# Mixture of experts: scatter gated on another counter, six fetched pair batches, later pair additions

**Trace summary.** How to read it: one execution, slowest core, us unless ns; L and a number is a source line. 1 busy time by engine, 2 the same in 40 slices (tenths; PEclk the granted TensorE clock), 3 DMA queues, 4 the chain that set the end, 5 groups by cost and what they waited for, 6 DMA issues and landing times. The chain is left out here.

```text
span 2799.8 us, 53033 instructions
## 1 busy us (share of the span) xinstructions
PE 2445.1 (87%) x16811; PEld 1863.4 (67%) x16811; DVE 2071.3 (74%) x3684; ACT 1672.0 (60%) x3132; POOL 1115.0 (40%) x1338
## 2 busy tenths in 40 slices
PE   8979699999999999556999978888659987999993
PEld 7969454444444444445999977888547766888882
DVE  4545589999999995696888876777665655887875
ACT  3336177778777778433666644444436765777772
POOL 0025003232323223345666633332336664665664
PEclk9989699999999999757999999999879998999997
DMA  3108623333333331451111105000021111777748
GB/s 83 38 9 338 168 40 60 59 59 59 58 54 54 53 56 21 107 195 31 37 37 37 37 19 207 0 0 0 1 81 44 43 44 59 233 249 238 237 152 263
DMA packets 161300, 249.23 MB, mean 89 GB/s; under 512 B 41644, under 2 KB 106901, under 8 KB 154232
## 3 DMA queue, kind: packets, MB, share of 16 engines
q1 hardware_dynamic: 128888, 208.77, 27.7%
q0 software_dynamic: 19712, 38.13, 4.7%
q10 hardware_dynamic: 12544, 0.39, 0.2%
HBM read 155.24 MB, written 93.41 MB: 89 GB/s over the span
## 5 line engine op out<-in xcount | busy, mean ns | idle before, releaser
L1054 ACT ACTIVATE probs<-score 128x748 f32<-128x748 f32 (+1 forms) x768 | 568.2, 793 | 116.4 <-PE score L879 115.1
L983 DVE TENSOR_REDUCE part_max<-to_dve 128x1 f32<-128x512 f32 (+1 forms) x768 | 480.1, 684 | 83.1 <-PE to_dve L860 82.7
L2752 DVE TENSOR_TENSOR m_hid_lo<-m_hid,m_hid_hi 128x512 fp32r<-128x512 f32 x408 | 289.2, 711 | 188.0 <-ACT m_hid_hi L2725 135.6
L860 PE MATMUL to_dve<-k_stack,q_stack 48*128 48x512 f32 (+3 forms) x1536 | 352.0, 368 | 21.8 <-DMA k_stack<-k_parts 21.0
L879 PE MATMUL score<-q_stack,k_stack 49*128 49x374 f32 (+1 forms) x1536 | 317.4, 389 | 3.1 <-ACT probs L1054 1.0
L916 PE MATMUL o_sum<-probs,v_sb 128*17 128x374 f32 (+1 forms) x3072 | 315.6, 483 | 0.1
L879 PEld LDWEIGHTS score<-q_stack,k_stack 49*128 49x128 f32 (+1 forms) x1536 | 161.8, 181 | 225.0 <-ACT probs L1054 199.7
L2648 POOL DMA_INDIRECT e_sums<-m_gated,m_row_in x216 | 213.2, 987 | 163.0 <-DVE m_gated L2770 109.7
L860 PEld LDWEIGHTS to_dve<-k_stack,q_stack 48*128 48x128 f32 (+1 forms) x1536 | 223.0, 187 | 81.4 <-DVE part_max L983 36.7
L781 POOL TENSOR_TENSOR o_rows<-o_raw,inverse 128x384 f32<-128x384 f32 x32 | 26.9, 840 | 590.1 <-DVE inverse L993 590.1
L2725 ACT CAST m_hid_hi<-m_hid 128x512 fp32r<-128x512 f32 x408 | 248.7, 610 | 0.0
(11 more groups left out here) (453 smaller groups left out, 6131.6 us busy)
## 6 DMA issues: line engine op xcount, KB each, us to landing
m_weights<-e_records SPq DMA_DIRECT2D x54, 1028.0 KB
q_stack<-q_parts SPq DMA_DIRECT2D x192, 93.5 KB, 3.2
k_stack<-k_parts SPq DMA_DIRECT2D x192, 93.5 KB, 4.3
e_slots<-blank SPq DMA_DIRECT2D x54, 260.0 KB, 3.7
m_row_in<-e_slots SPq DMA_DIRECT2D x54, 260.0 KB
m_weights<-e_sums SPq DMA_DIRECT2D x16, 640.0 KB
e_records<-l_parts SPq DMA_DIRECT2D x16, 512.0 KB, 3.8
v_rows<-v_out SPq DMA_DIRECT2D x16, 408.0 KB, 6.1
```

What stands on the lines that cost most here:

```text
L860: last = pe.matmul(ring[i % RING][0:ROWS[c], at_col:at_col + keys.stop - keys.start], q_stack[its_slot][rows, j, c * P:c * P + ROWS[c]], k ...
L983: dve.tensor_reduce(part_max[0:ROWS[c], k, j, c, 0:1], ring[i % RING][0:ROWS[c], :], AX.X, ALU.max).then_inc(used, 1)
L1054: act.activation(probs[0:n, s % 2, m, 2 * j:2 * j + 2, :], score[tile][0:n, :, 0:HALF], ACT.Exp).then_inc(tile_used, 1)
L2752: dve.tensor_tensor(hid_lo[:, f % RING, :], hid[:, f % RING, :], hid_hi[:, f % RING, :].bitcast(F32), ALU.subtract).then_inc(lo_done, 1)
```

**Starting point.**

| | before |
|---|---|
| time, median of 3 runs | 2807.71 us (2803.84 to 2809.96) |
| the profiled execution's own time | 2801.5 us |
| its span | 2799.8 us |
| granted TensorE clock, mean | 0.937 |
| PE (TensorE) busy | 2445.1 us, 87% |
| DVE (VectorE) busy | 2071.3 us, 74% |
| ACT (ScalarE) busy | 1672.0 us, 60% |
| POOL (GpSimd) busy | 1115.0 us, 40% |
| HBM read, written | 155.24 MB, 93.41 MB |

**Task.**

```python
def _L1_ffn_ref(x, gate_w, gate_b, sw1, sb1, sw2, sb2, rw1, rb1, rw2, rb2):
    t = x.reshape(-1, d)
    hs = jax.nn.gelu(jnp.einsum('td,nfd->ntf', t, sw1) + sb1[:, None, :], approximate=False)
    shared = jnp.einsum('ntf,ndf->td', hs, sw2) + sb2.sum(axis=0)
    probs = jax.nn.softmax(t @ gate_w.T + gate_b, axis=-1)
    top_v, top_i = jax.lax.top_k(probs, K)                      # K = 2 of E = 8
    cw = jnp.zeros_like(probs).at[jnp.arange(T)[:, None], top_i].add(top_v)
    hr = jax.nn.gelu(jnp.einsum('td,efd->etf', t, rw1) + rb1[:, None, :], approximate=False)
    oe = jnp.einsum('etf,efd->etd', hr, rw2) + rb2[:, None, :]
    routed = jnp.einsum('etd,te->td', oe, cw)
    return (shared + routed).reshape(b, s, d)
...
    h = h + _L1_ffn_ref(_layernorm(h, axis=-1), ...)
```

**Change tried.** The scatter's groups of four wait for `lo_done` where they waited for `hid_used`, at the same 7/8 of their number, and without the cap at block 160. The columns of the second choice are written for the first 84 tiles and for the last 12 apart, each as soon as that part's first scatter has landed; the scatters of both choices count on semaphores of their own for each part. At the end six pair batches are in flight where four were, the two new ones in the space of `row_in`, and VectorE's interleaved pair additions begin at block 398 instead of 394, one after every second block.

```diff
...
     shared_at = {j: m for m, (kind, j) in enumerate(chunks) if kind == "shared"}
     routed_at = {i: m for m, (kind, i) in enumerate(chunks) if kind == "routed"}
     EVAC, BACK, TURN = 1, 4, 4
-    LATE = starts[shared_at[EARLY]] + 10
+    LATE = starts[shared_at[EARLY]] + 14
+    PAIRS = WEIGHTS + 2
 
     def last_of(m):
         return starts[m] + sizes[m] - 1
...
         down = [ps(f"down{k}", [P, BLOCK]) for k in range(2)]
         turned, rounded, split, up_done, gelu_done, hi_done, lo_done, hid_used = (
             sem(s) for s in ("turned", "rounded", "split", "up_done", "gelu_done", "hi_done", "lo_done", "hid_used"))
-        kept, turned_back, returned, scattered, renamed, summed, added = (
-            sem(s) for s in ("kept", "turned_back", "returned", "scattered", "renamed", "summed", "added"))
+        kept, turned_back, returned, renamed, summed, added = (
+            sem(s) for s in ("kept", "turned_back", "returned", "renamed", "summed", "added"))
+        PARTS = [range(0, 7 * N // 8), range(7 * N // 8, N)]
+        scattered = [[sem(f"scattered{k}{x}") for x in range(2)] for k in range(TOP)]
         weights_in = [sem(f"weights_in{k}") for k in range(WEIGHTS)]
         rows_in = [sem(f"rows_in{k}") for k in range(ROWS_IN)]
         sent = [sem(f"sent{k}") for k in range(ROWS_IN)]
-        pair_in = [sem(f"pair_in{k}") for k in range(WEIGHTS)]
+        pair_in = [sem(f"pair_in{k}") for k in range(PAIRS)]
         stored = sem("stored")
 
         def up_weights(m, k, part):
...
 
         def pair_of(b):
 
-            return weights[:, b % WEIGHTS, 0:TILES * TOP * P].bitcast(F32).rearrange("p (c k d) -> p c k d", c=TILES, k=TOP)
+            whole = TILES * TOP * P
+            at = b % PAIRS
+            if at < WEIGHTS:
+                flat = weights[:, at, 0:whole].bitcast(F32)
+            else:
+                flat = row_in[:, :, :, :].rearrange("p r q d -> p (r q d)")[:, (at - WEIGHTS) * whole:(at - WEIGHTS + 1) * whole]
+            return flat.rearrange("p (c k d) -> p c k d", c=TILES, k=TOP)
 
         def down_bias(m):
             kind, i = chunks[m]
...
 
                 for i in range(WEIGHTS):
                     fetch_weights(i)
-                sp.wait_ge(scattered, 16 * TOP * N)
+                for k in range(TOP):
+                    for x, part in enumerate(PARTS):
+                        sp.wait_ge(scattered[k][x], 16 * len(part))
                 for i in range(AHEAD):
                     fetch_rows(i)
                 for i in range(ROUTED):
...
 
                 def fetch_pair(b):
                     first, whole = b * TILES * P * TOP, (TILES - 1) * P * TOP
-                    if b >= WEIGHTS:
-                        sp.wait_ge(added, b - WEIGHTS + 1)
+                    if b >= PAIRS:
+                        sp.wait_ge(added, b - PAIRS + 1)
                     sp.dma_start(pair_of(b)[:, 0:TILES - 1, :, :].rearrange("p c k d -> p c (k d)"),
                                  sums[first:first + whole, :].rearrange("(c p k) d -> p c (k d)", p=P, k=TOP)
-                                 ).then_inc(pair_in[b % WEIGHTS], 16)
+                                 ).then_inc(pair_in[b % PAIRS], 16)
                     sp.dma_start(pair_of(b)[0:LAST, TILES - 1, :, :].rearrange("p k d -> p (k d)"),
                                  sums[first + whole:first + whole + LAST * TOP, :].rearrange("(p k) d -> p (k d)", k=TOP)
-                                 ).then_inc(pair_in[b % WEIGHTS], 16)
+                                 ).then_inc(pair_in[b % PAIRS], 16)
 
                 def store(b):
                     sp.wait_ge(added, b + 1)
...
                 for k in range(ROWS_IN):
                     sp.wait_ge(sent[k], 16 * SUB * len(range(k, ROUTED, ROWS_IN)))
                 sp.wait_ge(kept, routed_at[ROUTED - 1] + 1)
-                for b in range(WEIGHTS):
+                for b in range(PAIRS):
                     fetch_pair(b)
                 for b in range(B):
                     store(b)
-                    if b + WEIGHTS < B:
-                        fetch_pair(b + WEIGHTS)
+                    if b + PAIRS < B:
+                        fetch_pair(b + PAIRS)
                 sp.wait_ge(stored, 32 * B)
 
             @block.gpsimd
             def _(pool):
-                for k in range(TOP):
-                    if k:
-                        pool.wait_ge(scattered, 16 * N * k)
-                        pool.tensor_copy(rows[:, :, P:P + 1], second[:, 0, :].unsqueeze(2)).then_inc(renamed, 1)
-                        pool.tensor_copy(rows[:, :, P + 1:P + 2], second[:, 1, :].unsqueeze(2)).then_inc(renamed, 1)
-                        pool.wait_ge(renamed, 2)
-                    for n in range(N):
-                        top = ROWS[n % TILES]
-                        if n % 4 == 0 and n + N * k:
-                            pool.wait_ge(hid_used, min((n + N * k) * 7 // 8, starts[routed_at[0]] - 2 * TURN))
+                def scatter(k, part):
+                    for n in part:
+                        top, at = ROWS[n % TILES], n + N * k
+                        if n % 4 == 0 and at:
+                            pool.wait_ge(lo_done, at * 7 // 8)
                         pool.indirect_dma_start(out=slots, out_offset=bass.IndirectOffsetOnAxis(
                             ap=places[0:top, k, n:n + 1], axis=0), in_=rows[0:top, n, :], in_offset=None
-                            ).then_inc(scattered, 16)
+                            ).then_inc(scattered[k][part is PARTS[1]], 16)
+
+                for part in PARTS:
+                    scatter(0, part)
+                for x, part in enumerate(PARTS):
+                    of = slice(part[0], part[-1] + 1)
+                    pool.wait_ge(scattered[0][x], 16 * len(part))
+                    pool.tensor_copy(rows[:, of, P:P + 1], second[:, 0, of].unsqueeze(2)).then_inc(renamed, 1)
+                    pool.tensor_copy(rows[:, of, P + 1:P + 2], second[:, 1, of].unsqueeze(2)).then_inc(renamed, 1)
+                    pool.wait_ge(renamed, 2 * x + 2)
+                    scatter(1, part)
                 for i in range(ROUTED):
                     pool.wait_ge(returned, routed_at[i] + 1)
                     for q in range(SUB):
...
                             in_=gated[:, i % 2, q, :], in_offset=None,
                             bounds_check=TOP * N * P - 1, oob_is_err=False).then_inc(sent[i % ROWS_IN], 16)
                 for b in range(B):
-                    pool.wait_ge(pair_in[b % WEIGHTS], 32 * (b // WEIGHTS + 1))
+                    pool.wait_ge(pair_in[b % PAIRS], 32 * (b // PAIRS + 1))
                     pool.wait_ge(returned, shared_at[((b + 1) * TILES - 1) // SUB] + 1)
                     h = g.h[:, b * TILES:(b + 1) * TILES, :]
                     pool.tensor_tensor(h, h, pair_of(b)[:, :, 0, :], ALU.add).then_inc(summed, 1)
```

**Predicted.** The prediction took TensorE to bound the experts' main phase, with the train of batches ending last; 2.6 us at the hand-over plus 5 us at the end gave 2807.7 - 7.6 = 2800.1 us, predicted 2800, range 2791 to 2808.

**Effect.** The kernel needs nearly the same time, 0.26% more.

With the change the kernel took 2815.46 us, median of 17 runs (2806.76 to 2823.96); the kernel before took 2807.83 us, median of 17 (2802.97 to 2812.63). The ratio is 1.0026, 95% interval 1.0017 to 1.0035: slower by some 7.6 us, where 7.6 us less were forecast. The profiled execution after the change took 2823.85 us (span 2822.1), the upper end of its runs, and the one before took 2801.5 us, the lower end of its own. So the two traces show where time goes in an exaggerated form: 22.3 us apart, against 7.6 us between the medians.

A forecast was written before the change was run, and what follows sets the result against it.

The forecast's parts named there:

- that the gate matters only at the scatter's end: Experts' main phase: the change touches it only at the hand-over to the first routed batch (2.6 us) and the end.
- 2.6 us at the hand-over: Hand-over to the first routed batch: the last four scatters, released sooner, end near 2350.0 instead of 2352.6, 2.6 us saved.
- The second column copy, taken as free: Hand-over: column copies in two parts remove a wait of some 2 us that the pacing absorbs anyway, so nothing gained.
- 5 us at the end: End: GpSimd's fifth to twelfth additions come at 3.26 us, not 4.52; of 8.8 us, DMA limits to 7.4, 5 taken.
- The blocked first addition: End: VectorE's 6.59 us wait before its first pair addition goes; TensorE's remaining work ends about 6 us earlier, not last.
- The strongest way to the other side: Deeper fetches crowd the stores, last stores land late, uncapped thresholds let last scatters go later: some 2814 us; slower, chance 0.08.

**Why the prediction was wrong.**

The forecast was 2800 us, 7.6 us less than before; the kernel took 2815.46 us, 0.26% more (interval 0.17% to 0.35%).

**The main cause.** During the 168 early blocks GpSimd's scatters wait in groups at a gate. This gate was moved from a counter of TensorE (down products done) to one of VectorE (low parts split). That alone, in the kernel before, gave 2820.28 us against 2808.38, ratio 1.0047 (1.0028 to 1.0065). With the rest of the change kept and the gate put back it was 2804.45 us, ratio 0.9982 (0.997 to 0.9995). So the gate costs some 12 us, and the rest of the change wins 4 to 5.

| gate of the scatter on | first scatter to first routed turn, us | down products' waits in it, us | TensorE's late signals to ScalarE, us |
|---|---|---|---|
| down products, kernel before | 299.1 | 26.9 | 46.6 |
| down products, rest of the change kept | 300.9 | 27.6 | 45.9 |
| down products, one earlier, rest kept | 293.8 | 24.7 | 43.3 |
| up products (TensorE), rest kept | 297.4 | 27.4 | 43.9 |
| splits, the change itself | 320.2 | 37.1 | 53.7 |
| splits, in the kernel before | 312.8 | 36.4 | 53.5 |
| splits, two later, rest kept | 316.9 | 38.3 | 62.0 |
| splits, at every second scatter, rest kept | 309.7 | 35.0 | 56.2 |
| ScalarE's rounding, rest kept | 305.9 | 33.3 | 53.1 |

The last column adds up, for ScalarE's Gelus that started over 0.3 us after TensorE's product, ScalarE and the buffer were all ready, how late they were. Each row is one profiled execution. No kernel gated by TensorE reaches 301 us, and none of the others is under 305 us. In time, the three gated by TensorE with the rest kept had ratios of 0.995 to 0.9982; the four gated on the splits 1.0016 to 1.0047; the one on the rounding 0.9991.

**The step that failed: that the gate matters only at the scatter's end.** The sum priced the new gate at its last four scatters and took it as neutral over the 168 blocks before. But the gate rules how GpSimd's scatters fall among the blocks, and they are not free: while they go out in a row, TensorE's signals reach the other engines late. With no gate at all the layer moved on by one block in 16.8 us and the kernel took 2988.64 us, ratio 1.0641; ScalarE stood 15.61 us at a time with TensorE's product done. In the changed kernel ScalarE's idle time of this kind that the profile puts down to no engine was 39.0 us in this stage, against 12.9 before (17.1 to 25.2 in the other kernels gated on the splits). TensorE's down products waited 10.2 us more, and in the profiled execution the clock did the rest: the granted clock of the stage, up to the hand-over, was 0.91 where it was 0.97, and 97 matmuls of 512 columns ran at the lower level against 31, which is 13.2 us. That part is not general: with the gate alone the matmuls at the lower level were 50. Both signs were in the trace before: waits of 2 to 3 us that no engine's work ended, and matmuls of 0.63 us behind the longest of them.

**The step that failed: 2.6 us at the hand-over.** It assumed that the last scatters are held by the gate and would be released sooner. TensorE's wait for the first routed rows was 12.91 us after and 12.84 before, and in none of the nine gated kernels under 11.6. After the change GpSimd issued its last 16 scatters with no further gate to wait at; it was behind its thresholds, not at them. It was so before as well: its last twelve scatters, from 2337.37 on, follow one another with 0.30 or 0.31 us between them, so an earlier release had nothing to give. (The 164th split, counted in the trace, starts at 2344.65; the one at 2343.25 is the 163rd.) The second column copy, taken as free, stood in that run with 1 us.

**The term that held, though smaller: 5 us at the end.** From the first pair fetch to the end of the span the traces show 68.2, 69.1 and 68.9 us in the three kernels with four batches and the old additions, and 64.5 to 67.2 in the seven with six batches and the later ones (65.8 in the mean): 2.9 us. The blocked first addition, 6.59 us, is gone as forecast. The stretch from the fifth to the twelfth addition of GpSimd, which was to give the 5 us, took 31.4 to 32.1 us in the three and 26.3 to 29.8 in the seven, 3.6 us less in the mean. But 1.3 us of it went again behind the last addition: from its start to the end of the span there are 8.4 us in each of the three and 9.65 to 9.75 in the seven. Over the whole end the DMA share was 0.88 before and 0.89 after, so the deeper fetches did not fill the engines. All of the change but its gate was worth 0.18% (0.05% to 0.3%), and the interval has room for the 5 us.

**The strongest way to the other side named the wrong place.** It gave 2814 us, close to the measured time, by late stores and by uncapped thresholds; that the number fits is luck. The last stores did come later, but by the 1.3 us above, and the kernel whose thresholds were two splits later and capped at 162 was as slow (ratio 1.0041).

**What stays open.** That the gate's counter is the cause is shown by the runs with that alone moved or put back. How it acts is read from the traces and was tested by none. It is not how early GpSimd is released: two splits later was as slow, one down product earlier was fast. During a run of scatters TensorE's signals come late, while those of ScalarE and VectorE do not (0.06 us at most). So a gate on TensorE's counter holds GpSimd back as well when those signals are stuck: it stood 6 to 13 times, for over 1 us, at a gate whose product was already done. In such a pause of the kernel before ScalarE got its own late signal too, 0.3 us ahead of GpSimd. A gate on the splits or on the rounding opened within 0.31 us, and the run goes on. This fits all nine gated kernels; a kernel with pauses set by hand would be the test. Nor is it shown what delays the signals. The Trainium skill ("SBUF — State Buffer", section "SBUF: two separate sides") says that on the engine side only the port pair shared by VectorE and GpSimd causes contention, and that ScalarE never waits on anyone. The traces do not speak against it: ScalarE's 15.61 us passed before TensorE's signal had come, and its instructions then took 0.69 and 0.61 us as ever.

**What to carry to other kernels.**

A gate that paces background work is part of the schedule of every block that it runs beside: price it over the whole stage, and not by the moment at which its last item goes out. Here a counter of TensorE, whose signals the scatters delay, was a good gate, whether ahead of or behind the others, and a counter of VectorE or ScalarE, whose signals they do not delay, was a worse one. Where an engine seems to stall, compare the end of what it waits for with its start, link by link: that tells a late signal from a slow engine. When a change has parts that act in different stages, time them apart: this one hid a gain of 4 to 5 us behind a loss of 12.

**What the hardware showed that was not expected.**

Indirect scatters of up to 128 rows, issued by GpSimd each 1.28 us in one unbroken run, kept TensorE's finished products from being noticed: ScalarE stood 15.61 us at a time with the product done, and the layer moved on by one block in 13 scatters, with the DMA engines at 0.15 of their time. ScalarE's signals to VectorE and VectorE's to TensorE still took effect within 0.03 and 0.06 us. Runs of four with a pause behind each, as in the routed chunks, left TensorE without such waits: busy 248.34 of 250 us before the change, from 2400 us on. A stall can also cost TensorE its clock: behind 5.52 us of idle time the matmuls took 0.63 us and not 0.39.
